# Sample positions broadcast through DRAM in place of selector matmuls, in a decoder layer

### Which function is being tuned?

```python
off = einsum('bqd,ed->bqe', Qp, Woff) + boff              # 80 offsets per token
loc_x = mod(ref + off + loc, sign_lens)                   # ref is the sample's shift, loc the token's position
ix = ((loc_x / (key_len - 1) * 2.0 - 1.0 + 1.0) * key_len - 1.0) / 2.0
x0 = floor(ix); dx = ix - x0
sk = 0.5 * ((1 - dx) * Kh[x0] + dx * Kh[x0 + 1])          # zero outside of the context
sv = 0.5 * ((1 - dx) * Vh[x0] + dx * Vh[x0 + 1])
scores = einsum('bhqd,bhqkd->bhqk', Qh / sqrt(16), sk)
ctx = einsum('bhqk,bhqkd->bhqd', softmax(scores), sv)
```

### What does the change do?

VectorE computes the 80 rows of positions (96 with padding before) and splits nothing. They are stored to DRAM as `sample_at`. Each unit, 8 rows of 256 positions, is read back by one transfer that gives every one of 120 partitions the same 8 KB. ScalarE then computes |place - position| and relu(1 - x), both in place and both from SBUF. There are three buffers `hat`, used in turn. The selector matmuls, their banks, `parts` and `ixp` go. The gathers keep their form and read `hat`. The queue of SyncE has a new order: the reads of the units stand among the stores of the rows and slots, and in front of `a_loads`.

```diff
+ROWS = NK * XH
+UNITS, HATS = 10, 3
...
+    ix_dram = nc.dram_tensor("sample_at", (B, ROWS, T), f32).ap()
...
-        sel_sb = sb("sel", [97, 32, S2], bf16)
+        place_sb = sb("place", [S2, 1])
...
-        ixp = sb("ixp", [97, 3, T], bf16)
-        nhat = [sb(f"nhat{j}", [S2, XH // 2, T]) for j in range(2)]
+        hat = [sb(f"hat{j}", [S2, XH // 2, T]) for j in range(HATS)]
...
-            def spread_parts(i):
-
-                wait_filled_before(Bk, sp, i)
-                sp.wait_ge(sem["parts"], total("parts", i, PER["parts"]))
-                for part in range(3):
-                    for g in range(3):
-                        sp.dma_start(ixp[bass.ts(part, 32), g, :], parts[bass.ts(g, 32), part, :])\
-                            .then_inc(sem["ixp_in"], 16)
+            def put_places(i):
+                sp.wait_ge(sem["loc"], total("loc", i, PER["loc"]))
+                sp.dma_start(ix_dram[i, :, :], loc).then_inc(sem["ix_out"], 16)
+
+            def get_places(i, units):
+                for u in units:
+                    if u == 0:
+                        at_least(sp, G["filled"], i * G["uses"])
+                        sp.wait_ge(sem["ix_out"], total("ix_out", i, PER["ix_out"]))
+                    elif u >= HATS:
+                        k, half = divmod(u - HATS, 2)
+                        if half:
+                            wait_filled(G, sp, i, f"gather{k}_{NC - 1}")
+                        else:
+                            sp.wait_ge(sem["hats_used"], total("hats_used", i, k + 1))
+                    j = u % HATS
+                    sp.dma_start(hat[j][:, :, :].rearrange("p h t -> p (h t)"),
+                                 ix_dram[i, 8 * u:8 * u + 8, :].rearrange("r t -> (r t)")
+                                 .partition_broadcast(S2)).then_inc(sem[f"hat_in{j}"], 16)
...
+            def places_and_stores(i):
+                put_places(i)
+                if not (isinstance(i, int) and i == B - 1):
+                    b_loads(i + 1)
+                get_places(i, range(5))
+                store_rows(i - 1)
+                get_places(i, range(5, 6))
+                store_slots(i - 1)
+                get_places(i, range(6, UNITS))
...
             with sp.Fori(2, B - 2) as i:
                 f_load(i + 2)
-                spread_parts(i)
-                b_loads(i + 1)
-                stores(i - 1)
+                places_and_stores(i)
                 a_loads(i + 2)
...
                    last = mm(bank[:, head * 32:(head + 1) * 32],
-                              nhat[half][:, h, c * P:(c + 1) * P],
+                              hat[(2 * k + half) % HATS][:, h, c * P:(c + 1) * P],
                               tab[:, head, :, :].rearrange("p a d -> p (a d)"))
...
-                def distances(k, half, part):
-
-                    for j in (2 * part, 2 * part + 1):
-                        bank = take(Bk, pe, i, f"dist{k}{half}_{j}")
-                        for m in range(2):
-                            r = (k % 2) * XH + half * XH // 2 + 2 * j + m
-                            last = mm(bank[0:S2, m * T:(m + 1) * T], sel_sb[:, r, :],
-                                      ixp[:, k // 2, :])
-                        last.then_inc(Bk["filled"], 1)
...
+            def weights(i, u):
+
+                j, n = u % HATS, u // HATS + 1
+                act.wait_ge(sem[f"hat_in{j}"], total(f"hat_in{j}", i, 16 * n))
+                act.activation(hat[j][:, :, :], hat[j][:, :, :], ACT.Abs, bias=place_sb[:, 0:1],
+                               scale=-1.0)\
+                    .then_inc(sem["habs"], 1)
+                act.wait_ge(sem["habs"], total("habs", i, u + 1))
+                act.activation(hat[j][:, :, :], hat[j][:, :, :], ACT.Relu, scale=-1.0, bias=1.0)\
+                    .then_inc(sem["nhat"], 1)
...
-                def distances(k, half, part):
-                    for j in (2 * part, 2 * part + 1):
-                        read_out(Bk, i, f"dist{k}{half}_{j}", nhat[half][:, 2 * j:2 * j + 2, :],
-                                 lambda b: b[0:S2, :].rearrange("p (m t) -> p m t", m=2), ACT.Abs)
-
-                def weights(k, half):
-
-                    wait_read(Bk, act, i, f"dist{k}{half}_2", f"dist{k}{half}_3")
-                    act.activation(nhat[half][:, :, :], nhat[half][:, :, :], ACT.Relu, scale=-1.0,
-                                   bias=1.0).then_inc(sem["nhat"], 1)
...
-                at_least(dve, sem["ixp_in"], total("ixp_in", i, 0))
-                for part in range(3):
-                    link(dve.tensor_copy(parts[:, part, :], loc), "parts")
-                    if part < 2:
-                        link(dve.tensor_tensor(loc, loc, parts[:, part, :], ALU.subtract), "parts")
```

More of the change, by code:

```diff
@@ L39 @@
 ROUND = 1.5 * 2.0 ** 23
-ZEROED, PREPARED = 8, 4
+ZEROED, PREPARED = 7, 4
 ZERO_DMAS = 6
@@ L54 @@
           + ["mix", "ms", "statT", "hid0", "hid1", "logit", "oT", "attn"])
-B_USES = (["x1T", "Qc", "off", "Kt", "Vt", "Qt"]
-          + [f"dist{k}{half}_{j}" for k in range(NK) for half in range(2) for j in range(XH // 4)])
+B_USES = ["x1T", "Qc", "off", "Kt", "Vt", "Qt"]
 R_USES = ["ctxT", "xout", "x2T", "route", "pos"]
@@ L68 @@
     orr=1, on=1, var1=4, rstd1=1, x1=2,
-    ctx_in=16, mask_in=16, length=4, loc=8, parts=5, ixp_in=144, nhat=10, hats_used=5, prod=5,
+    ctx_in=16, mask_in=16, length=4, loc=8, ix_out=16, hat_in0=64, hat_in1=48, hat_in2=48, habs=10, nhat=10, hats_used=5, prod=5,
     scr=4, scr_last=1, scs=2, sexp=1, att=3, av=1, av0=1, actx=2, var2=4, rstd2=1, x2=2, rmax=1,
@@ L90 @@
     A=["sums", "k_tok", "k_chan"] + INVERSE + LATE,
-    B=(["x1T", "Qc", "off", "tables", "Qt", "first0", "first1"]
+    B=(["x1T", "Qc", "off", "tables", "Qt", "hat0", "hat1"]
        + [f"{part}{k}{half}" for k in range(NK - 1) for half in range(2)
-          for part in ("gather", "dist", "hats")]),
+          for part in ("gather", "rest", "hats")]),
     R=["gather0", "gather1", "last", "max", "exp", "ctx", "ctxT", "xout", "norm", "x2T", "route",
@@ L310, in decoder_layer @@
         woff_sb = sb("woff", [P, 2, 96])
-        offb_sb = sb("offb", [96, 1])
-        refp_sb = sb("refp", [96, 1])
-        offc_sb = sb("offc", [96, 1])
+        offb_sb = sb("offb", [ROWS, 1])
+        refp_sb = sb("refp", [ROWS, 1])
+        offc_sb = sb("offc", [ROWS, 1])
         wr_sb = sb("wr", [P, 2, E])
-        sel_sb = sb("sel", [97, 32, S2], bf16)
-        posq = sb("posq", [96, T])
+        place_sb = sb("place", [S2, 1])
+        posq = sb("posq", [ROWS, T])
         eids = sb("eids", [P, E])
         ctxT_sb = sb("ctxT", [P, 2, S2])
[L321 to L325, removed]
+        mask_sb = sb("mask", [ROWS, S2], i32)
+        maskf = sb("maskf", [ROWS, S2])
+        msum = sb("msum", [ROWS, 1])
+        Lb = sb("L", [ROWS, 1])
+        rL = sb("rL", [ROWS, 1])
         x1T = sb("x1T", [P, 2, T])
@@ L328, in decoder_layer @@
         Qs = sb("Qs", [P, NC, D])
-        ixp = sb("ixp", [97, 3, T], bf16)
         tab = sb("tab", [S2, XH, 2, XD])
-        nhat = [sb(f"nhat{j}", [S2, XH // 2, T]) for j in range(2)]
-        loc_sb = sb("loc", [96, T])
-        tmp_sb = sb("tmp", [96, T])
+        hat = [sb(f"hat{j}", [S2, XH // 2, T]) for j in range(HATS)]
+        loc_sb = sb("loc", [ROWS, T])
+        tmp_sb = sb("tmp", [ROWS, T])
         loc, tmp = loc_sb[:, :], tmp_sb[:, :]
-        parts = sb("parts", [96, 3, T], bf16)
         gs = sb("gs", [P, NC, 2 + NK, XH, XD])
@@ L430, in decoder_layer @@
             (xb_sb[:, :, :], xbias.partition_broadcast(P)), (wr_sb[:, :, :], wr),
-            (sel_sb[:, :, :], selector), (posq[:, :], positions.partition_broadcast(96)),
+            (place_sb[:, :], positions[0:S2].unsqueeze(1)), (posq[:, :], positions.partition_broadcast(ROWS)),
             (eids[:, :], expert_ids.partition_broadcast(P)),
-            (offb_sb[:, :], boff), (refp_sb[:, :], ref_pos), (woff_sb[:, :, :], woff),
+            (offb_sb[:, :], boff[0:ROWS, :]), (refp_sb[:, :], ref_pos[0:ROWS, :]), (woff_sb[:, :, :], woff),
         ]
@@ L468, in b_loads, with store_rows, store_slots @@
                 sp.dma_start(ctxT_sb[:, :, :], ctxT[i, :, :, :]).then_inc(sem["ctx_in"], 16)
-                at_least(sp, sem["parts"], i * PER["parts"])
-                sp.dma_start(mask_sb[:, :], mask[i, :].partition_broadcast(96))\
+                at_least(sp, sem["length"], i * PER["length"])
+                sp.dma_start(mask_sb[:, :], mask[i, :].partition_broadcast(ROWS))\
                     .then_inc(sem["mask_in"], 16)
-            def stores(i):
+            def store_rows(i):
                 sp.wait_ge(sem["x2"], total("x2", i, 2))
                 sp.dma_start(x2_dram[i, :, :, :], x2[:, :, :]).then_inc(sem["x2_out"], 16)
+            def store_slots(i):
                 sp.wait_ge(sem["slots"], total("slots", i, PER["slots"]))
@@ L504, in _ @@
             f_load(2)
-            spread_parts(0)
+            put_places(0)
             b_loads(1)
```

(50 more changed lines are left out.)

### Where does the old version spend its time?

The page is one execution under the profiler, slowest core; times in us unless marked ns, Lnnn a source line. Parts: engine busy times, 40 slices in busy tenths (PEclk is TensorE's granted clock), DMA queues, the critical chain, the costliest instruction groups (busy, mean ns, idle before and its releaser), DMA issues. The chain is left out here.

```text
span 1788.1 us, 26386 instructions
## 1 busy us (share of the span) xinstructions
PE 1531.4 (86%) x9472; PEld 1387.3 (78%) x9472; DVE 1052.2 (59%) x2300; ACT 705.3 (39%) x1105; POOL 348.7 (19%) x282
## 2 busy tenths in 40 slices
PE   4776999899899989998998999899799299999940
PEld 3655888798788879787977978797698189999940
DVE  4956753884786388368738845771411346655625
ACT  1221653455355336435533643544344033323300
POOL 3103012322411231141114113211110200000035
PEclk7876886897789589778957976895655589999975
DMA  6101000000100000010000000000200104322323
GB/s 254 33 1 25 1 1 18 14 13 1 26 19 1 20 8 19 1 27 7 13 16 11 19 1 16 11 13 1 98 17 1 39 18 149 108 86 99 114 68 115
DMA packets 41883, 67.11 MB, mean 38 GB/s; under 512 B 12752, under 2 KB 29625, under 8 KB 38813
## 3 DMA queue, kind: packets, MB, share of 16 engines
q1 hardware_dynamic: 37818, 50.91, 8.9%
q0 software_dynamic: 3936, 14.51, 2.3%
HBM read 43.39 MB, written 21.00 MB: 36 GB/s over the span
## 5 line engine op out<-in xcount | busy, mean ns | idle before, releaser
L579 PEld LDWEIGHTS bank<-tab,nhat 120*128 120x128 f32 x2560 | 393.7, 244 | 5.0 <-issue 4.2
L579 PE MATMUL bank<-tab,nhat 120*128 120x32 f32 x2560 | 393.4, 318 | 0.0
L1265 DVE SCALAR_TENSOR_TENSOR acc<-vpad,msw,acc 128x256 f32<-128x256 f32 x736 | 333.4, 521 | 5.0
L979 ACT ACTIVATE nhat<-bank 120x512 f32<-120x512 f32 x320 | 174.4, 601 | 189.5 <-PE bank L579 189.1
L579 PE MATMUL bank<-ixp,sel 97*120 97x256 bf16 x640 | 134.6, 344 | 35.7 <-ACT nhat L979 35.1
L1086 ACT ACTIVATE nhat<-nhat 120x2048 f32<-120x2048 f32 x80 | 152.9, 1911 | 7.3
L579 PE MATMUL bank<-w_part,hT_part 128*128 128x256 f32 x1152 | 140.0, 283 | 0.0
L579 PE MATMUL bank<-xeT_part,w_part 128*128 128x512 f32 (+1 forms) x768 | 137.5, 341 | 1.5 <-DVE xeT_part L1573 1.5
L579 PEld LDWEIGHTS bank<-w_part,hT_part 128*128 128x128 f32 x1152 | 138.7, 192 | 0.0
L579 PEld LDWEIGHTS bank<-xeT_part,w_part 128*128 128x128 f32 x768 | 120.0, 192 | 18.6 <-issue 1.9
L579 PEld LDWEIGHTS bank<-ixp,sel 97*120 97x120 bf16 x640 | 88.3, 168 | 56.4 <-ACT nhat L979 53.5
(11 more groups left out here) (240 smaller groups left out, 2530.9 us busy)
## 6 DMA issues: line engine op xcount, KB each, us to landing
w<-in_w SPq DMA_DIRECT2D x16, 1024.0 KB, 9.4
expert_in<-gs POOLq DMA_DIRECT2D x6, 1024.0 KB, 11.4
xe<-expert_in SPq DMA_DIRECT2D x8, 768.0 KB, 7.2
expert_out<-ye SPq DMA_DIRECT2D x8, 768.0 KB, 4.1
xT<-in_xT SPq DMA_DIRECT2D x8, 256.0 KB, 2.9
xT_fusion<-in_xT SPq DMA_DIRECT2D x8, 256.0 KB, 2.7
x_tok<-in_x_tok SPq DMA_DIRECT2D x8, 256.0 KB, 2.7
x_rows<-x SPq DMA_DIRECT2D x8, 256.0 KB, 2.0
```

The costliest lines, as they stand in the source:

```text
L579: return nc.tensor.matmul(o, lhsT, rhs, start=first, stop=last)
L979: nc.scalar.activation(dst, view(bank), func, **kw).then_inc(was_read(ring, use), 1)
L1265: ins = dve.scalar_tensor_tensor(dst, src, w, dst, ALU.mult, ALU.add)
```

### How long did it take before?

| what | value |
|---|---|
| median of 3 runs | 1795.97 us (1791.83 to 1802.08) |
| profiled execution, span | 1788.1 us |
| TensorE matmul busy | 1531.4 us (86%) |
| VectorE busy | 1052.2 us (59%) |
| ScalarE busy | 705.3 us (39%) |
| GpSimd busy | 348.7 us (19%) |
| bytes moved by DMA | 67.11 MB, mean 38 GB/s |

### Did it help?

New time over old: 1.0162, so slower.

| what | before | after |
|---|---|---|
| median (4 runs each) | 1793.9 us | 1820.24 us |
| range | 1784.43 to 1802.08 us | 1814.86 to 1824.97 us |
| ratio to before, 95% interval | | 1.0162 (1.0121 to 1.0202) |
| profiled execution, span | 1788.1 us | 1823.2 us |
| mean granted clock of TensorE | 0.787 | 0.748 |

The kernel became 1.6% slower. TensorE lost 640 matmuls of 134.6 us, and its busy time fell by only 14.5 us: the matmuls that stayed took longer. Added up over the groups of the list (which overlap a little) they took 1519.6 us before and 1615.0 us after. First the page of the changed kernel: its busy line, the two groups of ScalarE's passes, some TensorE groups, the gathers first, and the new read.

The account below looks back on a forecast made before the run. TensorE was taken to set the pace in the middle; about 80 us from seven sequences and 17 us from the last, other transfers counted even, made about 95 us less: 1700 us, range 1640 to 1780 us.

Parts of the forecast that it names:

- ScalarE does two passes from SBUF, 3.8 us, in place of four evictions and one pass: On ScalarE, per unit: two passes of 1.91 us replace four evictions and one pass; no time entered the sum for it.
- The selector matmuls as time of TensorE, 55% of 149 us over seven sequences, about 80 us: Seven sequences before the last: removing selector matmuls and their idle time frees 149 us; about 55%, some 80 us, becomes gain.
- The last sequence, 17 us less: Last sequence: each of eight units, taking 9.1 us with 6.87 us of gathers, saves 2.2 us, 17 us together.
- The reads of 960 KB, which "just fit": Position reads per unit: 9.4 us of transfer plus two ScalarE passes, 13.2 us, fit within 13.7 us of gathers.
- The way to the other side, a clock that falls to about 0.67: Seven sequences: fewer wide matmuls lower TensorE's clock from 0.82, ending at about 1832 us; slower by over 0.5%: chance 0.08.

### Why was the prediction wrong?

The main cause of the measured outcome: ScalarE now makes each unit's weights in two passes over SBUF, 2.0 and 1.9 us, one right behind the other, and the small evictions on which the delta rule and the gate wait stand behind 3.9 us of its queue, where 3.0 us had stood at the same place. With the same two passes moved apart, so that other evictions came in between, and nothing else changed, the kernel took 1747.17 us, against 1820.24 us as changed: 1.0162 times the kernel before became 0.9723 times. In the other direction, the kernel before with such passes put in a row took 1842.9 us, 3.2% more than it took without; this run also gave ScalarE 43 us more to do.

The time is not lost as waiting alone. With the passes in a row or apart, TensorE was idle equally long by the profile, 306.3 and 307.5 us; but it was busy for 1516.9 us in the one and 1443.5 us in the other, with the same 8832 matmuls, at a mean granted clock of 0.748 and 0.778. The matmuls of the gate, of which the first wait for the small eviction `gst`, took some 41 us less (124.4 and 83.0 us). So ScalarE's order is the cause by experiment, and most of its effect is seen as slower matmuls at a lower granted clock; how the shift of the waits brings the clock down was not shown.

**"ScalarE does two passes from SBUF, 3.8 us, in place of four evictions and one pass": this step failed.** The prediction put no time into its sum for that. As an amount it was right: ScalarE's busy time fell, from 705.3 to 692.7 us. But the prediction counted how long ScalarE works and never asked what stands behind it in its queue. A sign of it was in the page of the kernel before: TensorE already stood idle for 9.7 us before the gate's matmuls, waiting for `gst`. It became 16.0 us with the two passes in a row and 4.1 us with them apart. The stretch of each period in which the delta rule's inverse runs took 518.1 us over six sequences before, 569.3 us as changed and 510.1 us with the passes apart. That waits cost time of their own too is shown by the kernel before with the two passes: 91.5 us in place of 87.8 us for such a stretch at nearly the same clock (0.85 and 0.87), 2.2 us of it idle time of TensorE.

**The selector matmuls as time of TensorE, 55% of 149 us over seven sequences, about 80 us: far too much.** TensorE was busy for 138.6 of 150 us there, and the prediction took it to set the pace. But the 134.6 us of matmuls that left came back in two ways. Part of the selectors had stood in gaps of VectorE's work: with them gone TensorE waited 53.9 us for VectorE's `actx` (12.9 us before) and 42.5 us for its `Tb` (23.1 us before). And the other matmuls took longer at the lower clock, 1615.0 us in place of 1519.6 us, added up over their groups. With the selectors cut to one matmul of 8 columns per bank and everything else as before, 64.8 us of their 170.3 us of busy and idle time went and the kernel took 1770.53 us, 1.2% less. Even the changed kernel with its passes apart gained only 24.6 us up to the start of the last sequence (1233.6 us in its trace against 1258.2 us before), not 80 us. That is what the runs show in place of the 80 us: a loss of 48.1 us over six periods as changed.

**The last sequence, 17 us less: right.** It took 14.0 us less, and a unit 6.85 us in place of 9.1 us. There the gathers stood alone, and TensorE did set the pace.

**The reads of 960 KB, which "just fit": right, and with room.** A read landed in 6.6 us, not the 9.4 us taken from the weights' row, and ScalarE waited 14.2 us for reads in the whole kernel. With the reads cut to an eighth the kernel took 1814.24 us.

**The way to the other side, a clock that falls to about 0.67: seen, but smaller, and not the whole cause.** Over 150 us of the middle it fell from 0.82 to 0.74, over the whole kernel from 0.787 to 0.748. That this way's 1832 us lies near the measured 1820.24 us is in part luck: the clock fell by less, and of ScalarE this way named only late reads that would hold it. With 640 useless matmuls put back where the selectors had stood, the clock was 0.777 to 0.792 and the other matmuls took 1520.6 us, as before; yet the kernel was still 1.27% slower than before. So the matmuls slowed by the lower clock can account for most of what was saved and did not show, but not alone for the loss. It also follows ScalarE's order: with the passes apart it stood at 0.778, below the kernel before, and the kernel was 2.8% faster. The Trainium skill, TensorE: Matmul & The Clock Gate, section HAM oscillation — how this bites in real kernels, says that a kernel whose short runs of matmuls are broken up by waits for transfers falls back to the low clock each time, so that the next run starts at it. The waits here are for other engines, and the traces agree only in part: three such stretches with the passes apart had 3.7 to 5.1 us of idle time each and a clock of 0.84 to 0.96, two with the passes in a row 5.7 to 7.0 us and 0.77 to 0.81, but within the three and within the two the one with the most idle time had the highest clock.

What stays open: how the order on ScalarE lowers the clock; whether the gap between the two passes matters or the earlier place of the first, for no run moved both together; why the changed kernel with its passes apart still needs 77.5 to 87.1 us in most of these stretches and 96.5 us in one of them; and how much of the loss each of ScalarE's evictions carries.

### What carries over to other kernels?

Before work is moved onto an engine that is only 39% busy, look at what stands behind it in that engine's order: here the block without a gap counted, and not the sum. Long passes of a side task are best put between the short evictions of the critical one; moving one pass by a segment was worth 73 us here. And the busy time of matmuls that fill the gaps of another engine's chain is not what taking them out gives back: look first at what TensorE would wait for in their place, and at the clock that the other matmuls would get.

### What did the runs show of the hardware?

A transfer that gives 120 partitions the same 8 KB of DRAM, 960 KB in all, landed in 6.6 us in the median, faster than a plain 1024 KB load of weights (9.1 us, issued in pairs). Cut to 1 KB per partition it took 3.0 us. A selector matmul cut from 256 columns to 8 fell only from 344 to 217 ns in the mean, with its weight load kept. And 640 matmuls more, 117.8 us of TensorE's time, came with a higher granted clock (0.777 to 0.792 in place of 0.748 to 0.756) and no longer a kernel. With the order of one ScalarE pass changed, the same 128 matmuls of 128x256 in float32 took 438 ns in place of 616 ns in the mean.
